# Max scores four key tiles ahead of the scores in place of five, late queries a step sooner, the last shift turned one step later

### Which function is being tuned?

```python
def _L0_ffn_ref(x, ...):            # 16 heads of 16, 2048 tokens
    q, k, v = heads(Wq, bq), heads(Wk, bk), heads(Wv, bv)
    q_norm = q / jnp.linalg.norm(q, axis=-1, keepdims=True)
    q_scaled = (q_norm + query_embedding[None]) * jax.nn.softplus(temperature)[None]
    attn = jnp.einsum('bhqd,bhkd->bhqk', q_scaled, k) / math.sqrt(hd)
    attn = jax.nn.softmax(attn, axis=-1)
    h = jnp.einsum('bhqk,bhkd->bhqd', attn, v)
    ...                             # gates from h, then out @ Wp.T + bp
x = x + 0.5 * _L0_ffn_ref(_layernorm(x), ...)
x = x + _L0_attn_ref(_layernorm(x), ...)      # recurrence and MLP
x = x + 0.5 * _L0_ffn_ref(_layernorm(x), ...)
```

### What was edited?

LEAD goes from 5 to 4. So the prologue has 81 elements in place of 85, and 40 steps of work beside them in place of 42; 236 steps of the loop have max elements in place of 235. Q_FIRST goes from 3 to 2: the projection, norm, turning and splitting of the queries of chunks 1 to 3, and the projection of the values with them, stand one step sooner. The last element of the ring, the last chunk's shift, leaves the head of its step: it is turned at the end of step LAST_SHIFT = 236, the first without maxes, behind that step's scores and the products of the step before it.

```diff
-LEAD = 5
+LEAD = 4
...
-Q_FIRST, Q_STEPS = 3, 10
+Q_FIRST, Q_STEPS = 2, 10
...
+        LAST_SHIFT = NC * U - U - LEAD
...
-                    if e < RING and ring(e)[1] is None:
+                    if e < RING - 1 and ring(e)[1] is None:
                         element(e)
                         e += 1
-                    more = e < RING
+                    more = e < RING - 1
                     for half in range(2):
...
                     if g >= 1:
                         products(g - 1)
+                    if g == LAST_SHIFT:
+                        element(RING - 1)
                 products(NC * U - 1)
```

### What does the profiler show before the change?

One profiled execution on the slowest core, in us unless ns is written; L12 is line 12 of the kernel. 1 busy time (PEld: TensorE's weight loads), 2 busy tenths in 40 slices (PEclk: granted clock), 3 DMA queues, 4 the chain that ended last, 5 costly groups with the idle time before them and its releaser, 6 DMA issues.

```text
span 7206.4 us, 121216 instructions
## 1 busy us (share of the span) xinstructions
PE 6817.7 (95%) x47564; PEld 2413.0 (33%) x47616; DVE 6156.3 (85%) x11796; ACT 4747.1 (66%) x5895; POOL 155.7 (2%) x57
## 2 busy tenths in 40 slices
PE   6999899999899989999989998999999999899998
PEld 3222353222422235322242224532233222462222
DVE  7999649997899964999789995499978999559996
ACT  3777536777477753677747775367774777537776
POOL 0000000000000000000000000000000000000000
PEclk9999999999999999999999999999999999999999
DMA  5000012000400001100040000110004000021100
GB/s 158 19 19 1 1 37 69 19 19 10 133 19 19 1 1 55 51 19 19 13 130 19 19 1 1 60 46 19 19 13 129 19 19 1 1 66 41 31 7 24
DMA packets 186385, 242.90 MB, mean 34 GB/s; under 512 B 15552, under 2 KB 164032, under 8 KB 185792
## 3 DMA queue, kind: packets, MB, share of 16 engines
q1 hardware_dynamic: 185792, 234.91, 11.7%
HBM read 124.75 MB, written 109.05 MB: 32 GB/s over the span
## 4 chain that ended last, share of the span: by engine, by line
DVE 74%; PE 18%; ACT 4%; issue 3%; DMA 0%; SPq 0%; DVEq 0%; another core or an unknown queue 0%; ACTq 0%; PEldq 0%
DVE pmax L931 66%; PE ps L1218 3%; PE ps L1535 3%; ACT work L636 2%; PE ps L1359 2%; PE ps L1243 2%; PE ps L1392 1%; PE ps L1258 1%; PE ps L1381 1%; PE ps L1474 1%; PE ps L1455 1%; PE ps L1300 1%; DVE st_words L1071 1%; DVE x_res L996 1%; DVE mrow L923 1%
## 5 line engine op out<-in xcount | busy, mean ns | idle before, releaser
L931 DVE TENSOR_REDUCE pmax<-ps 128x1 f32<-128x512 f32 x8192 | 5102.6, 684 | 97.8 <-PE ps L1381 53.2
L636 ACT ACTIVATE work<-ps 128x1024 f32<-128x1024 f32 x4096 | 3996.0, 1021 | 1139.8 <-PE ps L1359 1127.7
L1359 PE MATMUL ps<-work,k 64*128 64x512 bf16 (+1 forms) x16384 | 3197.9, 380 | 6.8 <-ACT work L636 0.8
L1381 PE MATMUL ps<-k,work 64*128 64x512 bf16 x8192 | 2785.6, 385 | 77.2 <-DVE pmax L931 75.4
L1392 PE MATMUL ps<-work 128*32 128x512 f32 x16384 | 2183.9, 605 | 4.8 <-ACT work L636 4.8
L1359 PEld LDWEIGHTS ps<-work,k 64*128 64x128 bf16 (+1 forms) x16384 | 966.3, 94 | 2093.2 <-ACT work L636 1584.0
L1381 PEld LDWEIGHTS ps<-k,work 64*128 64x128 bf16 x8192 | 747.7, 93 | 1303.8 <-DVE pmax L931 1028.7
L1392 PEld LDWEIGHTS ps<-work 128*32 128x32 f32 x16384 | 323.1, 108 | 510.0 <-issue 495.3
L951 DVE RECIPROCAL rden<-ps 128x16 f32<-128x16 f32 x128 | 32.3, 253 | 419.1 <-PE ps L1455 416.6
L1218 PE MATMUL ps<-work,wfc 128*128 128x512 f32 x512 | 223.2, 594 | 10.0 <-ACT work L543 10.0
L1535 PE MATMUL ps<-wmlp,work 128*128 128x256 f32 x1024 | 223.0, 379 | 0.0
(11 more groups left out here) (147 smaller groups left out, 3396.8 us busy)
## 6 DMA issues: line engine op xcount, KB each, us to landing
q_lead<-work SPq DMA_DIRECT2D x128, 256.0 KB, 2.8
k<-k_lead SPq DMA_DIRECT2D x48, 512.0 KB, 6.5
work<-q_lead SPq DMA_DIRECT2D x48, 512.0 KB, 11.3
k_lead<-work SPq DMA_DIRECT2D x64, 256.0 KB, 2.8
q_rest<-work SPq DMA_DIRECT2D x64, 256.0 KB, 2.6
k_lead<-stage_words SPq DMA_DIRECT2D x64, 256.0 KB, 3.3
k<-k_rest SPq DMA_DIRECT2D x48, 256.0 KB, 7.7
work<-q_rest SPq DMA_DIRECT2D x48, 256.0 KB, 12.7
```

Source lines behind the costliest of these rows:

```text
L636: act.activation(prob[:, g % 2, 2 * half:2 * half + 2, :], ps[:, E_BANK + 2 * half:E_BANK + 2 * half + 2, :], ACT.Exp)\
L931: ve.tensor_reduce(pmax[:, at:at + 1], ps[:, bank, :], AX.X, ALU.max).then_inc(max_free, 1)
L1359: return pe.matmul(ps[:, E_BANK + 2 * (h % LOW) + h // LOW, :], k6[rows, at_k:at_k + P], q6[rows, at_q:at_q + CH], start=not rest, stop=bo ...
L1381: pe.matmul(ps[:, bank, :], q6[lead_rows(h), at_q:at_q + P], k6[lead_rows(h), at_k:at_k + CH], start=True, stop=True).then_inc(max_ready, 1)
```

### What were the times without the change?

| | |
|---|---|
| median of 3 runs | 7208.95 us |
| profiled execution, its own time | 7208.54 us |
| profiled execution, span | 7206.4 us |
| TensorE matmul busy | 6817.7 us (95%) |
| VectorE busy | 6156.3 us (85%) |
| ScalarE busy | 4747.1 us (66%) |
| max reductions on VectorE (L931) | 8192, 5102.6 us |
| their share of the chain that ended last | 66% |
| exp on ScalarE (L636) | 4096, 3996.0 us |

### Did it help?

Change in run time: -0.26%.

With the change the kernel takes 7188.17 us, the median of 8 runs (7186.24 to 7192.73); the kernel before took 7207.38 us beside it (7203.9 to 7214.02, 8 runs). The ratio is 0.9974, with a 95% interval of 0.9963 to 0.9985: 19.2 us, or 0.26%, faster.

A forecast was written before the change was run, and what follows sets the result against it. VectorE was taken to bound the kernel where the change acts. Gains of 2.1 and 1.4 us per pass, less 0.5 us, made 3.0 us net, 24 us over eight passes: 7185 us, range 7176 to 7201.

The forecast's parts named there:

- the two gains: Tail of each attention pass: net 2.1 us from one step less, about 1.4 us from the moved last shift; together 3.5 us.
- the cost ahead of the main loop: Start of each pass: sooner queries ahead of early maxes and the wait for the third query part, together 0.5 us.
- One step without maxes less in the tail: After the last max: one of 21 steps goes; 2.48 us less ahead of the loop, 0.40 more within, net 2.1 us per pass.
- The last shift behind the next step's scores and products: After the last max: TensorE's 1.43 us block by the shift gets covered, giving about 1.4 us per pass.
- Moved maxes cost VectorE nothing in the main loop: Main loop: VectorE runs there without a gap, so moving four maxes into it takes no time from VectorE.
- The later chunks' shifts, two steps ahead of use in place of three, would still arrive: Main loop: each shift, turned 5.0 us ahead of its first score, was expected to fit, small transfers taking 2 to 3 us.
- the strongest way to the other side: Landing over 3 us: each of 112 shifts stops TensorE 0.3 to 0.6 us, 34 to 67 us, ending near 7235 us.
- the third query part would hold up the loop's start: Loop start: its chain moves up 1.24 us, the start 2.48 us, so it may stick out by 0.2 us or so.
- sooner queries stand ahead of early maxes: Early maxes: a query's matmuls come ahead of them, where VectorE already waits 0.54 us; within the 0.5 us for both.

### Why was the prediction right, and which cost it put too low?

The prediction was 7185 us, within 7176 to 7201, and faster; measured were 7188.17 us against 7207.38. The direction, the range and the two gains hold. One term of the sum, the cost ahead of the main loop, was about three times too small, and one of its reasons was the wrong one; a part of the cost, TensorE's clock, had no place in the sum. So the gain was 19.2 us where 24 was forecast. That the time is only 3.2 us off is luck in part: the kernel before took 1.6 us less in its eight runs than the 7208.95 us from which the forecast was reckoned.

The main cause of the outcome is the tail of each attention pass. From the last chunk's last maximum to the first instruction behind the attention, a pass took 49.11 us before and 45.39 us after, 29.8 us less over eight passes. The start of each pass took back 12 us of it in the traces; the medians leave 29.8 - 19.2 = 10.6 us.

- **One step without maxes less in the tail.** A lead shorter by one step leaves one step less in which VectorE has nothing to do. Forecast at 2.1 us per pass. With LEAD 4 and the sooner queries but the shift left in place, the tail was 1.98 us shorter. Right.
- **The last shift behind the next step's scores and products.** Forecast at about 1.4 us per pass. With the shift alone moved, the tail was 1.58 us shorter and the kernel took 7195.59 us against 7204.11; that is 8.5 us where the tails give 12.6, within its interval of 1 to 14. Right, and in the tails the two gains add: 3.56 us from the parts, 3.72 us from the whole.
- **Moved maxes cost VectorE nothing in the main loop.** The stretch from the second shift's copy to the last chunk's last maximum took 567.59 us before and 567.51 after. The stretch in which the moved maxes stand, from the first shift's copy to the second's, took 40.51 and 40.59 us when unread matmuls held TensorE's clock up in both kernels. Right.
- **The later chunks' shifts, two steps ahead of use in place of three, would still arrive.** The same stretch holds 14 of them per pass and did not grow, so none of them stopped TensorE for a time that VectorE felt. If they came late, by the prediction, TensorE would stop for 34 to 67 us in all; its idle time ahead of all exact scores together is 8.8 us, against 6.8 before. Right; this was the strongest way to the other side, and the traces rule it out.
- **The cost ahead of the main loop, taken as 0.5 us per pass.** This is the term that was put too low. From the first max to the second shift's copy a pass took 106.23 us before and 107.74 after: 1.5 us, or 12 us over eight passes in place of 4. The trace of the kernel after is that of its longest run, 4.6 us over the median, so 1.5 us is rather an upper figure. The prediction named two reasons. The first, that the third query part would hold up the loop's start, costs nothing: TensorE does wait 0.46 us there in the first pass, but with the clock held up VectorE had 24 maxes without a gap across that point. The second, that sooner queries stand ahead of early maxes, is real: VectorE's gaps in the first 20 us of the maxes sum to 3.16 us before and 3.74 after, in each pass within 0.02 us. The early gap grew by 1.17 us, and 0.59 us of that came back at a later one. With the clock held up in both kernels the start differs by 0.70 us.
- **What was not in the sum: TensorE's clock.** The other half, 1.58 - 0.77 = 0.81 us per pass in the traces, goes with the half clock. When the late projections of the values are done, TensorE has little to issue between maxes and idles for 0.1 to 0.9 us at a time; the granted clock then falls to 1.2 GHz. It stays there for 7.2 us per pass before and 10.2 us after, and in the first pass it fell some 5 us sooner. Unread matmuls put into those steps kept it at 1.00 in all passes and took 1.58 us per pass off the changed kernel (7176.55 us against 7204.11 before) but only 0.77 off the kernel before (7201.33 against 7208.91). That the half clock costs time in both kernels is shown by this. That the change made it cost more rests on the traces alone, as by the medians the unread matmuls gave 8.4 and 7.6 us. The Trainium skill tells of this in "TensorE: Matmul & The Clock Gate", section "A second HAM failure mode: psum-queue depth-cycling": with matmuls of 512 columns that go through PSUM banks in turn, a TensorE that idles briefly and often between groups of matmuls can fall to half clock and climb back. The trace agrees: the max matmuls go through three banks in turn, the longest idle stretch of TensorE in the 5 us ahead of the fall in the first pass was 0.52 us, and 10.2 us after the fall the granted clock was back at 1.00.

Going by parts of the change: the sooner queries alone made the kernel slower, 7218.2 us against 7204.11; LEAD 4 with them was even with before, 7206.08 us against 7204.11, because it shortens the tail by the 2 us per pass that the start loses (1.98 against 1.83); and the moved shift makes the gain that is left. The medians of the parts, 8.5 us gained by the shift alone and 2.0 us lost by the other two together, make 6.5 us and not 19.2; intervals of some 7 us to either side leave room for that, and no run settles it. LEAD 4 alone was not tried, as the kernel's own bound on the prologue's length does not admit it with the late queries at step 3.

That the sooner queries bring the fall sooner is shown. In the three kernels with sooner queries and no unread matmuls it came 61.9 to 64.5 us behind a pass's first max in 20 of 24 passes; in the two with the queries left where they were it came 67.9 to 70.8 us behind it in 15 of 16. What in the arrangement does it stays open. In the first pass TensorE was busy for 1.27 us of the 2 us ahead of it, against 1.75 us in the kernel before at that time; but the kernel before had such a stretch too, from 139 to 141 us with 1.10 us busy, and kept its clock for 8 us more. Passes of one kernel differ as well: the mean granted clock of the 20 us around the first shift's copy is 0.66 to 0.91 in the kernel after.

The half of the cost that is not the clock's, 0.70 us per pass, lies where the queries' matmuls stand ahead of the maxes. When those of the first late query were put one step back, with the clock held up later on, the early gap of VectorE fell from 1.71 to 0.54 us, one of 1.85 us opened a step later, and the kernel took 7186.1 us against 7208.91. No place for them that costs nothing was found.

### What carries over to other kernels?

Where one engine bounds a loop and its work runs ahead of the consumer, each step of lead comes back as a step of tail in which that engine idles, here 2 us per pass. Cut the lead as far as the hand-overs still arrive (a lead of 4 steps was enough here, and 3 was not tried), and put the last hand-over behind work that is ready. When work moves to make room for that, look at each place it lands in: the same matmuls one step sooner, alone, cost 9.7 us in the trace and 14.1 us by the medians, a third to a half of what the tails gave. And where TensorE isn't the bottleneck and idles often between small jobs, read its granted clock before and after a move: a few unread matmuls per step were worth 8.4 us by the medians and 12.6 us in the traces.

### What did the runs show of the hardware that was not expected?

TensorE fell to 1.2 GHz without a long idle stretch ahead of it: in the first pass of the kernel after it was busy for 1.77 and 1.27 us of the two windows of 2 us ahead of the fall, and its longest idle stretch in the 5 us ahead was 0.52 us. Added bf16 matmuls of 512 columns, one or three per step, kept the granted clock at 1.00 there in eight passes of eight, in both kernels. With the clock held, the passes of the changed kernel repeat almost exactly: the distance from first to second shift copy is 40.59 us in all eight, against 40.83 to 43.21 us without.

Such a fall goes with lost time at another place too. With the first late query's matmuls one step back the granted clock fell 13 us behind the first max in three of eight passes, for 3.4 us each, and in these the stretch up to the first shift's copy took 67.65 us in place of 66.07.
